# Turning y through three PSUM banks, and two splits before each scan, in the ninth slot of a Mamba stage

## The edit

The second turn goes to the bank Y of the outputs, the third to ZX and the fourth to X, in place of ZX, X, ZX; the waits of the turns and of the outputs follow the banks. VectorE makes two splits before each of the two scans in place of one, and none after them. The arithmetic is the same.

```diff
     X, ZX, ST, Y, ACC = 0, 1, 2, 3, 4
+    TURNS = (X, Y, ZX, X)
...
                 def outputs(b, m):
                     i = b * MI + m
+                    if m == MI - 2 and b + 1 < rows:
+                        w.wait_ge(yt_low, (b + 1) * TQ + 1)
                     w.wait_ge(xp_ready, i)
...
                 def turn_y(b, q):
                     w.wait_ge(eyes_loaded[0])
                     w.wait_ge(y_scaled, b * TQ + q)
-                    if q >= 2:
-                        w.wait_ge(yt_low, b * TQ + q - 2)
-                    elif q:
+                    if q == 0:
+                        w.wait_ge(x_conv, b * MI - 1)
+                    elif q == 1:
+                        w.wait_ge(w_ready, b * MI - 3)
+                    elif q == 2:
                         w.wait_ge(xp_ready, b * MI - 1)
                     else:
-                        w.wait_ge(x_conv, b * MI - 1)
+                        w.wait_ge(yt_low, b * TQ)
                     for k in range(KT):
-                        done = e.transpose(ps[:, q % 2, k * P:(k + 1) * P], y[:, q, k * P:(k + 1) * P], eye)
+                        done = e.transpose(ps[:, TURNS[q], k * P:(k + 1) * P], y[:, q, k * P:(k + 1) * P], eye)
                     done.then_inc(y_turned.sem, 1)
...
                     for b, m in tile_of(t - 1):
                         weigh_x(b, m)
-                        for q, j in ((0, 0), (1, 1)):
+                        for j in range(2):
                             for b1 in made_ready(t):
-                                split_y(b1, q)
+                                split_y(b1, 2 * j)
+                                split_y(b1, 2 * j + 1)
                             scan(b, m, j)
                     if t < 0:
-                        split_y(0, 0)
-                        split_y(0, 1)
+                        for q in range(TQ):
+                            split_y(0, q)
...
                     for b in made_ready(t):
-                        split_y(b, 2)
-                        split_y(b, 3)
```

More of the change, by code:

```diff
@@ L975, in split_y @@
                     w.wait_ge(z_summed, b * MI - 1)
-                    e.activation(yt[0][:, :, q * P:(q + 1) * P], ps[:, q % 2, :].rearrange("p (k t) -> p k t", k=KT), ACT.Copy).then_inc(yt_high.sem, 1)
+                    e.activation(yt[0][:, :, q * P:(q + 1) * P], ps[:, TURNS[q], :].rearrange("p (k t) -> p k t", k=KT), ACT.Copy).then_inc(yt_high.sem, 1)
                 def tap_cb(b, n):
@@ L1159, in split_y @@
                     w.wait_ge(yt_high, b * TQ + q)
-                    e.tensor_tensor(yt[1][:, :, cols], ps[:, q % 2, :].rearrange("p (k t) -> p k t", k=KT),
+                    e.tensor_tensor(yt[1][:, :, cols], ps[:, TURNS[q], :].rearrange("p (k t) -> p k t", k=KT),
                                     yt[0][:, :, cols].bitcast(F32), ALU.subtract).then_inc(yt_low.sem, 1)
```

## The computation

```python
def _mamba2_block(x, norm_w, in_proj_w, conv_w, conv_b, dt_bias, A_log, D_skip, gnorm_w, out_proj_w):
    zxbcdt = _rms(x, norm_w) @ in_proj_w                  # D = 512 -> z 1024, x 1024, B 128, C 128, dt 16
    z = zxbcdt[..., :D_INNER]
    xBC = zxbcdt[..., D_INNER:D_INNER + CONV_DIM]
    dt = jax.nn.softplus(zxbcdt[..., -H_M:] + dt_bias)
    padded = jnp.pad(xBC, ((0, 0), (D_CONV - 1, 0), (0, 0)))
    conv = conv_b + sum((padded[:, k:k + L, :] * conv_w[:, k] for k in range(D_CONV)))
    xBC = jax.nn.silu(conv)                               # xh, Bm, Cm
    ...
    def step(h, inp):
        dec, u, bt, ct = inp
        h = h * dec[:, :, None, None] + u[..., None] * bt[:, None, None, :]
        y = jnp.einsum('bhpn,bn->bhp', h, ct)
        return (h, y)
    ...
    y = ys.transpose(1, 0, 2, 3) + D_skip[None, None, :, None] * xh
    u = _rms(y.reshape(b, L, D_INNER) * jax.nn.silu(z), gnorm_w)
    return resid + u @ out_proj_w
```

## Where the time went without the edit

| | |
|---|---|
| median of 3 runs | 3176.33 us (3176.02 to 3177.12) |
| profiled execution | 3175.65 us, span 3173.6 us |
| mean granted TensorE clock | 0.978 |
| TensorE matmuls busy | 2989.7 us (94%) |
| VectorE busy | 2229.5 us (70%) |
| ScalarE busy | 1507.9 us (48%) |
| GpSimd busy | 1727.1 us (54%) |

### Profiler output for the unedited kernel

How to read it: one execution, slowest core, us unless ns; L and a number is a source line. 1 busy time by engine, 2 the same in 40 slices (tenths; PEclk the granted TensorE clock), 3 DMA queues, 4 the chain that set the end, 5 groups by cost and what they waited for, 6 DMA issues and landing times. The chain is left out here.

```text
span 3173.6 us, 48865 instructions
## 1 busy us (share of the span) xinstructions
PE 2989.7 (94%) x17936; PEld 2232.7 (70%) x17936; DVE 2229.5 (70%) x3541; ACT 1507.9 (48%) x3252; POOL 1727.1 (54%) x1605
## 2 busy tenths in 40 slices
PE   8799999993999999999999999999999689999998
PEld 7655555552777787778777777777787567777775
DVE  3388899983877777778777777777777666666643
ACT  2257777764333333333433333333333267666663
POOL 0148999984666765676567666766675411111110
PEclk9999999996999999999999999999999889999999
DMA  5323333331322232223223312322232554444523
GB/s 192 113 66 102 101 109 103 106 129 60 116 73 84 90 105 84 84 91 104 73 83 103 104 60 86 114 93 71 79 119 81 158 149 129 141 141 148 157 77 99
DMA packets 198941, 331.48 MB, mean 104 GB/s; under 512 B 50592, under 2 KB 87072, under 8 KB 198192
## 3 DMA queue, kind: packets, MB, share of 16 engines
q1 hardware_dynamic: 198272, 327.58, 32.3%
q10 hardware_dynamic: 432, 0.79, 0.1%
HBM read 249.98 MB, written 78.32 MB: 103 GB/s over the span
## 5 line engine op out<-in xcount | busy, mean ns | idle before, releaser
L94 PE MATMUL mb_ps<-mb_yh,mb_wih 128*128 128x512 f32 (+1 forms) x1216 | 496.5, 408 | 15.3 <-DVE mb_cv L1111 10.9
L95 PE MATMUL mb_ps<-mb_yl,mb_wih 128*128 128x512 f32 (+1 forms) x1216 | 483.1, 397 | 0.0
L96 PE MATMUL mb_ps<-mb_yh,mb_wil 128*128 128x512 f32 (+1 forms) x1216 | 481.6, 396 | 0.0
L1111 DVE SCALAR_TENSOR_TENSOR mb_cv<-mb_ps,shared,mb_cv 128x511 f32<-128x511 f32 (+2 forms) x480 | 356.1, 742 | 84.1 <-ACT mb_cv L982 70.5
L1271 POOL TENSOR_TENSOR mb_xw<-mb_xp,shared 128x192 f32<-128x192 f32 x256 | 214.9, 856 | 338.2 <-DVE shared L1149 239.8
L1683 POOL TENSOR_TENSOR l_sc<-l_sc,l_rs 128x616 f32<-128x616 f32 x64 | 77.9, 1217 | 515.9 <-DVE l_rs L1661 515.9
L1278 POOL TENSOR_TENSOR shared<-shared,mb_g 128x512 f32<-128x512 f32 x256 | 324.7, 1288 | 0.0
L1149 DVE TENSOR_TENSOR_SCAN shared<-shared,mb_eyes 128x512 f32<-128x512 f32 x256 | 317.6, 1277 | 0.2 <-DMA shared<-scratch_decay 0.2
L1263 POOL TENSOR_TENSOR shared<-shared 128x512 f32<-128x512 f32 x128 | 165.7, 1295 | 255.3 <-DVE shared L1120 255.3
L1284 POOL TENSOR_TENSOR shared<-mb_ct,shared 128x384 f32<-128x384 f32 x256 | 296.8, 1179 | 0.0
L94 PEld LDWEIGHTS mb_ps<-mb_yh,mb_wih 128*128 128x128 f32 (+1 forms) x1216 | 224.0, 184 | 82.9 <-DVE mb_cv L1111 17.9
(11 more groups left out here) (236 smaller groups left out, 7391.7 us busy)
## 6 DMA issues: line engine op xcount, KB each, us to landing
shared<-scratch_decay SPq DMA_DIRECT2D x128, 512.0 KB, 5.3
shared<-scratch_prefix SPq DMA_DIRECT2D x128, 384.0 KB, 4.1
first_x<-in_xT SPq DMA_DIRECT2D x64, 256.0 KB, 2.6
l_xb<-in_x SPq DMA_DIRECT2D x64, 256.0 KB, 3.1
scratch_y<-l_y SPq DMA_DIRECT2D x64, 256.0 KB, 3.4
mb_y<-scratch_y SPq DMA_DIRECT2D x64, 256.0 KB, 4.8
scratch_o<-mb_y SPq DMA_DIRECT2D x64, 256.0 KB, 4.7
early_o_in<-scratch_o SPq DMA_DIRECT2D x64, 256.0 KB, 6.0
```

The costliest lines, as they stand in the source:

```text
L94: e.matmul(out, w[0], x[0], start=start, stop=False)
L95: e.matmul(out, w[0], x[1], start=False, stop=False)
L96: return e.matmul(out, w[1], x[0], start=False, stop=stop)
L1111: e.scalar_tensor_tensor(out=cv[:, ring, n:S], in0=ps[:, bank, 0:S - n], scalar=cw[:, j, k:k + 1], in1=cv[:, ring, n:S], op0=ALU.mult, op1 ...
```

## Expected

The prediction took TensorE to set the pace in the Mamba stage. From 3176.3 us it took 19.6 us for fifteen slots and perhaps 0.4 us from the first turns, giving 3156.4 us, within 3153.5 to 3162.

## Measured

The kernel now needs 0.73% less time.

The changed kernel takes 3152.63 us (median of 4 runs, 3151.95 to 3153.52) against 3176.18 us (4 runs, 3174.98 to 3177.12): 23.55 us less, a ratio of 0.9927 with a 95% interval of 0.9911 to 0.9943. That is faster, by 0.7% and clear of the noise, as forecast.

A forecast was written before the change was run, and what follows sets the result against it.

The forecast's parts named there:

- TensorE sets the pace there, and the three waits are pure loss: Mamba stage: TensorE busy 1556 of 1590 us, VectorE 1195; TensorE stalls before the second to fourth turns of y, once per batch.
- the last splits are done just in time with one scan fewer ahead of them: Ninth slot: VectorE ends the last splits near 1422.1 us instead of 1423.1; projection of C could start near 1422.6.
- the waits cost their recorded idle time, 1.3 us a slot: Ninth slot, TensorE: waits of 0.51 and 0.41 us, the fourth turn like the third; fifteen slots make 19.6 us.
- a turn with its piece of output projection takes 1.3 us: Ninth slot, TensorE never waiting: second to fourth turns start at about 1417.0, 1418.3 and 1419.6 us.
- half a microsecond to spare: Fourth turn of y: the first low split ends at about 1419.1 us, so its bank is free some 0.5 us early.
- the later second scan costs nothing, and that all that follows the projections moves with them: VectorE's second scan ends about 1.4 us later, where VectorE idles 4.67 us before convolving C; later work moves with the projections.
- What the forecast feared of the later scan: Slower case: the scan delays GpSimd's weighing and the batch's last outputs by 1.4 us fifteen times, giving 3197 us; slower 0.02.
- The forecast's other term: Turns before the first batch: they hold the other 1.5 us of waits, of which perhaps 0.4 us is gained.

## Afterwards

### Why the direction was right and the forecast gain too small

The main cause of the measured outcome: in the ninth slot, which prepares the next batch row, TensorE no longer waits between the four turns of y, and the path from the first turn to the projection of C fell from 8.20 to 6.48 us in each of fifteen rows. Of these 1.72 us, 1.51 us reach the row period (107.06 to 105.55 us): 22.7 of the 23.55 us by which the median fell, 3176.18 to 3152.63 us.

**That TensorE sets the pace there, and the three waits are pure loss: right.** With only the second turn's wait put back into the changed kernel, the slot (from the first turn to the projection of C) grew from 6.48 to 7.02 us and the period from 105.55 to 105.87 us; the period grew by 0.22 us less because the collision described below went away.

**That the last splits are done just in time with one scan fewer ahead of them: right, so the gain takes both the banks and the order.** After the change they end at 1416.08 us and the projection of C starts at 1416.25. With the banks alone, and VectorE's old order, it waited 0.57 us for the last split and the outputs 0.30 us for the second, and the slot was 7.49 us; with VectorE's new order and the old banks it was 7.63 us.

**That the waits cost their recorded idle time, 1.3 us a slot: this is the term that was mis-sized.** They cost 1.85 us, and only the recorded part was in the forecast's sum of 15 x 1.3 = 19.6 us. Idle time is counted from the end of the last matmul, but in a stream without waits the next one starts before that end. Before the change the last matmul ahead of the second turn starts at 1416.59 and ends at 1416.99; the turn starts at 1417.50, which is recorded as 0.51 us. After the change the same turn starts 0.23 us behind the start of that matmul, so before the change it could have started at 1416.82: the wait cost 0.68 us. The other two cost 0.59 and 0.58 us, from turn to turn against the 1.14 us without waits, with 0.41 and 0.39 recorded. The kernel with VectorE's new order and the old banks shows this for one wait taken away: 0.39 us recorded, 0.57 us gained in the slot and in the period.
The Trainium skill, page "TensorE: Matmul & The Clock Gate", section "Step-by-step: what each phase is for", says that a matmul's drain through the array is overlapped by the filling of the next one, which a matmul by itself cannot hide; the trace agrees in that neighbours in the stream overlap by 0.16 us, though the profile models the ends of matmuls and so the size of the overlap.

**That a turn with its piece of output projection takes 1.3 us: wrong by the same slip.** The forecast took 1.73 us between two turns and subtracted only the recorded 0.41. It takes 1.14 us. So the fourth turn arrives at its bank at 3.42 us after the first, not with half a microsecond to spare, and starts at 3.54: the first split frees the bank 0.12 us late. No wait is printed for it, since it is shorter than the overlap.

**That the later second scan costs nothing, and that all that follows the projections moves with them: nearly right, but 0.2 us a row were given back.** VectorE's second scan now ends 7.4 us after the first turn instead of 6.3. GpSimd's work behind it moved with it: its addition of squares ends 13.75 us after the first turn instead of 12.53. VectorE's negation for dt follows the projections and starts 13.38 us after the first turn instead of 15.11. So the two came to overlap, and the negation took 0.90 us instead of 0.68. With either half of the change alone they stay apart, and it takes 0.68 us. The convolution of B followed later, and TensorE's wait for it grew from 0.18 to 0.40 us. With that addition alone held back until after the negation, the negation took 0.68 us, the wait 0.18 us and the period 105.35 us; fifteen rows are 3 us, and the kernel took 3148.87 us against 3152.63 (in another set of runs). What the forecast feared of the later scan, 1.4 us lost in every row by GpSimd's weighing and the last outputs (3197 us), did not come.
The Trainium skill, page "SBUF — State Buffer", section "Who interferes with whom", says that a VectorE instruction with two inputs in SBUF contends with a GpSimd instruction that reads SBUF. The Trainium skill calls the shared ports an exclusive lock there and says, of VectorE's two-port modes, that the later instruction is fully blocked. This negation reads SBUF twice and started 0.37 us before the end of the addition. The case bears out the contention, but the negation grew by 0.22 us and not by 0.37, and GpSimd's spans are too rough to tell whether it was blocked or slowed.

Together, per row: 1.31 us recorded idle, plus 0.54 us of lost overlap, less 0.12 us that the fourth turn still loses, less 0.22 us given back, is 1.51 us. Fifteen rows give 22.7 us where the forecast had 19.6. About 1 us of the 23.55 is left over. The forecast's other term, perhaps 0.4 us from the turns before the first row, came to 1.1 us there (7.18 to 6.07 us from the first turn to the projection of C). The whole stretch from the first turns to the second row's turns shrank by 2.5 us in the two traces and the code behind the last turns by 1 us, while the first turn starts 4.1 us later. Part of the 2.5 us may be the clock and not the change: between 790 and 880 us the mean granted clock is 0.92 before and 0.96 after. The 4.1 us are already there at TensorE's last matmul of layer 0 (727.67 and 731.77 us). Among six traces the first turn starts at 766.5 and 768.0 us in the two kernels with the old banks and at 769.6 to 771.4 us in the four with the new; whether that is chance isn't shown. So I can't split this remainder.

The range was too narrow on its lower side: nothing in it stood for a price of a wait other than the recorded one. (The forecast's sum as written comes to 3156.3 us, not 3156.4, which changes nothing.)

### What to carry to other kernels

To price a wait of TensorE, compare start to start with the same sequence where nothing waits; the idle time that the profile prints leaves out the overlap with the matmul before, here 0.17 to 0.19 us a wait, a third of the recorded 0.51 us and nearly half of the 0.39 us. When a change lets one engine's work slide by a microsecond, look at what it then runs beside: an operation of VectorE on the path can grow when a GpSimd operation that has no part in that path comes to lie on it. And a stall between two engines may need both sides changed; here the new order alone gave 0.57 us a row and the new banks alone 0.71, and the two together 1.51.

### What the runs showed of the hardware

- A matmul of 128x512 after another starts 0.23 us behind it and is recorded for 0.39 to 0.40 us, so it overlaps the next one by 0.16 us in the record; a turn that started 0.12 us late showed no idle time in the profile.
- VectorE's 16x512 operation with two SBUF inputs took 0.68 us alone and 0.90 us when it started 0.37 us before the end of a 128x512 GpSimd addition; with the addition behind it, it took 0.68 us again.
- The start of the Mamba stage varied between 766.5 and 771.4 us in six traces with the same code of layer 0 before it, while four timed runs of the changed kernel spread over 1.6 us. Before and after the change the mean granted clock was 0.91 and 0.89 between 110 and 240 us and 1.00 in both from 240 to 700 us.
